# Cross-attention and feed-forward on 8 cores: context gathered transposed, rows stacked by head group, maxima interleaved from the third pass

### Which function is being tuned?

```python
# x (4,1024,512), ctx (4,2048,512), mask (4,1,1,2048); 16 heads of 32; keys with mask == 0 get -inf
q, k, v = ln(x) @ Wq.T + bq, ctx @ Wk.T + bk, ctx @ Wv.T + bv
attn = softmax(where(mask == 0, -inf, q @ k.T / sqrt(32)))
x = x + (attn @ v) @ Wo.T + bo
x = x + tanh(ln(x) @ w1 @ w2 @ w3 + bias)
```

### Which lines change?

Host side, the context is laid out so that a gathered tile arrives transposed, the columns of Wq and Wk are permuted so that one head group is 128 consecutive rows, and w1 and w2 are one tensor. In the kernel the context is split into its high and low part from the gathered tile by ScalarE and GpSimd, without transposes; each block of a head group is stacked by one transfer (12 for `qs` and 12 for `ks`, before 24 and 24); the loads of wv and w3 are issued behind the first stacks, mask and constants from ScalarE's queue. The maxima begin after the third of the 96 passes, 26 of them and one transpose among the passes, in banks of their own. The constants have one column less and one product gives row numbers. Further, the low part of the first three head groups of the attention is made by GpSimd, the denominators are used from their bank, and two tiles of the output projection stand ahead of the branch for further keys.

```diff
-    c[:NT, C_FIRST:C_FIRST + P] = t[:, None] * P
...
+    c[:, C_ROW:C_ROW + P] = t[:, None] * P + np.arange(P)[None, :]
...
-        AHEAD = 14
-        RATE = 3.2
+        AHEAD = 10
+        RATE = 3.8
...
-        ALONE = 27
-        BEHIND = 2
+        ALONE = 3
...
-                if u >= 3 and u % 2:
-                    steps.append(("den", (u - 3) // 2, 0))
+                if u >= 4 and u % 2 == 0:
+                    steps.append(("den", (u - 4) // 2, 0))
...
-            todo.append(("weigh", UNITS - 1, 0))
-            return todo + [("den_unit", UNITS - 2, 0), ("den_unit", UNITS - 1, 0)]
...
+            return todo + [("den", PAIRS - 1, 0), ("den_unit", UNITS - 2, 0), ("den_unit", UNITS - 1, 0), ("weigh", UNITS - 1, 0)]
...
+        TAKE = {("weigh", 6, 0): 0, ("weigh", 10, 0): 1, ("den", 5, 0): 2}
+        SPREAD = {("scores", 8, 0): 0, ("scores", 12, 0): 1, ("den", 5, 0): 2}
+        HIGH_A = {9: 0, 13: 1, 15: 2}
...
+        def nat_bank(turn):
+            return turn % 2 if turn < TURNS_BEFORE else 4 + turn % 2
+        WF_BANK = (2, 3, 6, 7)
...
-        STACKED = (slice(0, 1), slice(1, HG))
-        def stack(eng, dst, parts, sources, done, groups_):
+        BLOCKS = len(Q_PARTS)
+        STACKED = 16 * BLOCKS
+        def stack(eng, dst, parts, sources, done, m):
             for block_, part in enumerate(parts):
-                for g in range(4):
-                    eng.dma_start(dst[block_ * DK:(block_ + 1) * DK, :, :].bitcast(F32).rearrange("r (m g) n -> r m g n", g=4)[:, groups_, g, :],
-                                  sources[part][g * DK:(g + 1) * DK, groups_, :].bitcast(F32)).then_inc(done, 16)
+                eng.dma_start(dst[block_:TERMS:BLOCKS, 4 * m:4 * m + 4, :].bitcast(F32),
+                              sources[part][:, m, :].bitcast(F32)).then_inc(done, 16)
...
-                    sp.dma_start(x_sb[:, :, :], x.rearrange("(t p) d -> p t d", p=P)).then_inc(x_in, 16)
-                sp.dma_start(w1_raw[:, kc, :], w1[:, kc, :]).then_inc(w12_in[kc], 16)
-                sp.dma_start(w2_raw[:, kc, :], w2[:, kc, :]).then_inc(w12_in[kc], 16)
-                if kc == 0:
-                    sp.dma_start(mask_sb[:, :], mask).then_inc(mask_in, 16)
-                    sp.dma_start(const[:, :], const_in).then_inc(const_ld, 16)
+                    sp.dma_start(x_sb[:, :, :], x).then_inc(x_in, 16)
+                sp.dma_start(pair_raw[:, kc, :, :], w12[kc, :, :, :]).then_inc(w12_in[kc], 16)
...
-            sp.dma_start(wq_raw[:, :, :], wq).then_inc(wq_in, 16)
+            for half in range(2):
+                sp.dma_start(wq_raw[:, 2 * half:2 * half + 2, :], wq[:, 2 * half:2 * half + 2, :]).then_inc(wq_in[half], 16)
             sp.dma_start(bqkv_c[:, :], bqkv).then_inc(bqkv_in, 16)
             sp.dma_start(wk_raw[:, :, :], wk).then_inc(wk_in, 16)
-            sp.dma_start(wv_raw[:, :, :], wv).then_inc(wv_in, 16)
-            sp.dma_start(bo_b[:, :], bo.partition_broadcast(P)).then_inc(bo_in, 16)
-            sp.dma_start(w3_raw[:, :, :], w3).then_inc(w3_in, 16)
...
+            sp.dma_start(qs[MASK_ROW:MASK_ROW + 1, :, :].bitcast(F32).rearrange("p h (a n) -> p (h a) n", n=P),
+                         ones[0:1, :].bitcast(F32).unsqueeze(1).to_broadcast([1, H * QT, P])).then_inc(qs_rows, 16)
...
-            sp.wait_ge(q_l, 1)
-            stack(sp, qs, Q_PARTS, (qst_hi, qst_lo), q_stacked[0], STACKED[0])
-            sp.wait_ge(ctxT_ps, GT)
-            sp.dma_start(qs[MASK_ROW:MASK_ROW + 1, :, :].bitcast(F32).rearrange("p h (a n) -> p (h a) n", n=P),
...
-            for part in range(2):
-                stack_k(0, part)
-            for part in range(2):
-                sp.wait_ge(k_stacked[part], 16 * 12)
-            sp.dma_start(x_late[:, :, :], x.rearrange("(t p) d -> p t d", p=P)).then_inc(x_again, 16)
+            stack_q(0)
+            sp.dma_start(wv_raw[:, :, :], wv).then_inc(wv_in, 16)
+            stack_q(1)
+            stack_k(0, 0)
+            stack_q(2)
+            stack_k(0, 1)
+            sp.dma_start(w3_raw[:, :, :], w3).then_inc(w3_in, 16)
+            stack_q(3)
+            stack_k(0, 2)
+            stack_k(0, 3)
+            sp.dma_start(bo_b[:, :], bo.partition_broadcast(P)).then_inc(bo_in, 16)
+            for m in range(HG):
+                sp.wait_ge(k_stacked[m], STACKED)
+            sp.dma_start(x_late[:, :, :], x).then_inc(x_again, 16)
...
-            w12_high(0, range(KC))
-            w12_low(0, range(2))
...
-            w12_low(0, range(2, KC))
-            w12_high(1, range(KC))
-            w12_low(1, range(KC))
-            w12_high(2, range(KC))
+            w12_high(0, range(KC))
...
-            w12_low(2, range(KC))
-            w12_high(3, range(KC))
+            w12_low(0, range(KC))
+            for kc in range(1, KC):
+                w12_high(kc, range(KC))
+                w12_low(kc, range(KC))
...
-                if m >= 1:
-                    for j in ((0, 1), (2, 3), ())[m - 1]:
-                        pe.wait_ge(ctx_in[j], 16)
-                        transposes(4 + j, lambda c: ctx_sb[:, j, c * P:(c + 1) * P]).then_inc(ctxT_ps, 1)
-            pe.wait_ge(wk_l, KC)
-            pe.wait_ge(ctxT_l, GT)
...
+                pe.wait_ge(p12_l, m + 1)
+                for left, right in ((wk_hi, ctxT_hi), (wk_hi, ctxT_lo), (wk_lo, ctxT_hi)):
+                    if m == 0 and right is ctxT_lo:
+                        pe.wait_ge(ctxT_l, GT)
+                    for kc in range(KC):
+                        if m == 0 and left is wk_hi and right is ctxT_hi:
+                            pe.wait_ge(ctxT_h, GT)
+                            pe.wait_ge(wk_h, kc + 1)
+                        if m == 0 and left is wk_lo:
+                            pe.wait_ge(wk_l, kc + 1)
...
+                if what == "nat" and p == 0:
+                    pe.wait_ge(q_stacked[n], STACKED)
+                    pe.wait_ge(k_stacked[n], STACKED)
...
-            more(pe, groups, hint)
+                out_proj(0, early)
+                out_proj(1, early)
+            early, late = range(HG - 1), range(HG - 1, HG)
             def out_proj(t, groups_):
...
+            pe.wait_ge(wo_l, KC)
+            out_proj(0, early)
+            out_proj(1, early)
+            more(pe, groups, hint)
...
+            act.dma_start(mask_sb[:, :], mask).then_inc(mask_in, 16)
+            act.dma_start(const[:, :], const_in).then_inc(const_ld, 16)
...
-            def raw_p12(m):
-                act.wait_ge(p12_ps, m + 1)
-                A.activation(w12_raw[:, m, :], ps[:, m, :], ACT.Copy, accum_out=row_sum[:, m:m + 1]).then_inc(p12_raw, 1)
...
+            for j in range(GT):
+                high_ctx(j)
+            act.wait_ge(bqkv_in, 16)
+            high_q(0)
             act.wait_ge(wk_in, 16)
             for kc in range(KC):
                 high(wk_hi[:, kc, :], wk_raw[:, kc, :], wk_h)
-            act.wait_ge(bqkv_in, 16)
-            high_q(0)
             high_q(1)
-            high_ctx(0)
-            high_ctx(1)
+            act.wait_ge(p12_sum, KC)
+            A.activation(minus_mean[:, :], row_sum[:, :], ACT.Copy, scale=-1.0 / D).then_inc(p12_mean, 1)
+            act.wait_ge(p12_mean, 1)
+            high_p12(0)
...
-            high_ctx(3)
+            high_p12(2)
+            high_p12(3)
             high_q(3)
...
+            for m in range(HG):
+                high_k(0, m)
             act.wait_ge(w3_in, 16)
             for kc in range(KC):
                 high(w3_hi[:, kc, :], w3_raw[:, kc, :], w3_h)
-            for m in range(HG):
...
-                    G.indirect_dma_start(dst[:, j, :], None, ctx, bass.IndirectOffsetOnAxis(ap=rows_i[:, n:n + 1], axis=0)
+                    G.indirect_dma_start(dst[:, j, :, :].rearrange("p a c -> p (a c)"), None, ctx, bass.IndirectOffsetOnAxis(ap=rows_i[:, n:n + 1], axis=0)
...
-            for kc in range(KC):
-                if kc == GATHER_AT:
-                    pool.wait_ge(rows_ready, 1)
-                    gather(0, ctx_sb)
-                low_chunk(wq_lo, wq_raw, wq_hi, wq_h, wq_l, kc)
+            pool.wait_ge(rows_ready, 1)
+            gather(0, ctxT_raw)
+            low(wq_lo, wq_raw, wq_hi, wq_h, wq_l)
+            for j in range(GT):
+                pool.wait_ge(ctxT_h, j + 1)
+                G.tensor_tensor(ctxT_lo[:, j, :, :], ctxT_raw[:, j, :, :], ctxT_hi[:, j, :, :].bitcast(F32), ALU.subtract).then_inc(ctxT_l, 1)
             low(wk_lo, wk_raw, wk_hi, wk_h, wk_l)
             low(wv_lo, wv_raw, wv_hi, wv_h, wv_l)
             low(w3_lo, w3_raw, w3_hi, w3_h, w3_l)
-            pool.wait_ge(q_l, HG)
-            pool.wait_ge(ctxT_ps, GT)
-            stack(G, qs, Q_PARTS, (qst_hi, qst_lo), q_stacked[1], STACKED[1])
...
+            LOW_A_AFTER = {5: 0, 6: 1}
+            def low_a(hg):
+                pool.wait_ge(a_h, hg + 1)
+                G.tensor_tensor(a_lo[:, hg, :], a_raw[:, hg, :], a_hi[:, hg, :].bitcast(F32), ALU.subtract).then_inc(a_l, 1)
```

(75 more changed lines are left out.)

246 lines of the change are left out of this document (122 added, 124 removed).

### Where does the old version spend its time?

How to read it: one execution, slowest core, us unless ns; L and a number is a source line. 1 busy time by engine, 2 the same in 40 slices (tenths; PEclk the granted TensorE clock), 3 DMA queues, 4 the chain that set the end, 5 groups by cost and what they waited for, 6 DMA issues and landing times.

```text
span 179.7 us, 2070 instructions; the slowest of 8 cores (173.4 to 179.7 us)
## 1 busy us (share of the span) xinstructions
PE 155.3 (86%) x736; PEld 103.1 (57%) x736; DVE 117.2 (65%) x214; ACT 78.7 (44%) x121; POOL 87.9 (49%) x64
## 2 busy tenths in 40 slices
PE   0399599699999939993999999999999995999991
PEld 0277378488888827872786444354443322888890
DVE  0435567899239105882589865694699896469962
ACT  2120229844695111120226896476477962111241
POOL 1011258990399970001396499778858740000071
PEclk9999759999999996999699999999999999999999
DMA  4799999812413699994604200000000002000014
GB/s 112 160 316 173 270 325 301 277 69 56 105 24 79 149 240 248 227 212 82 230 0 131 109 0 2 0 4 4 0 2 4 0 0 62 7 5 0 0 58 175
DMA packets 8592, 18.95 MB, mean 105 GB/s; under 512 B 1586, under 2 KB 2498, under 8 KB 7938
## 3 DMA queue, kind: packets, MB, share of 16 engines
q1 hardware_dynamic: 7490, 15.37, 31.8%
q0 software_dynamic: 1088, 3.41, 7.3%
HBM read 11.24 MB, written 1.05 MB: 68 GB/s over the span
## 4 chain that ended last, share of the span: by engine, by line
PE 54%; DMA 11%; SPq 8%; POOL 8%; issue 8%; ACT 5%; DVE 5%; POOLq 0%
PE ps L395 10%; PE ps L544 10%; DMA w_raw<-in_w 7%; PE ps L424 6%; PE ps L414 5%; PE ps L512 5%; PE ps L378 4%; PE ps L380 4%; PE ps L379 4%; PE ps L432 4%; SPq L280 3%; DMA ks<-kst_lo 3%; DVE m_run L952 3%; POOL wq_lo L817 3%; POOL sums L834 2%
## 5 line engine op out<-in xcount | busy, mean ns | idle before, releaser
L952 DVE TENSOR_REDUCE m_run<-ps 128x1 f32<-128x512 f32 x64 | 44.0, 691 | 27.0 <-PE ps L395 26.3
L834 POOL TENSOR_TENSOR sums<-prob 128x2048 f32<-128x2048 f32 x7 | 32.1, 4585 | 10.4 <-ACT prob L678 10.4
L678 ACT ACTIVATE prob<-ps 128x1024 f32<-128x1024 f32 x32 | 31.3, 1023 | 12.9 <-PE ps L414 12.6
L395 PE MATMUL ps<-ks,qs 97*128 97x512 f32 x64 | 27.8, 437 | 6.4 <-DMA ks<-kst_lo 3.0
L395 PEld LDWEIGHTS ps<-ks,qs 97*128 97x128 f32 x64 | 12.6, 198 | 20.7 <-DVE m_run L952 10.8
L414 PE MATMUL ps<-qs,ks 99*128 99x512 f32 x64 | 20.3, 411 | 0.0
L424 PE MATMUL ps<-prob,vals 128*32 128x512 f32 x128 | 17.0, 604 | 0.0
L878 POOL TENSOR_TENSOR y_out<-y_out,x 128x512 f32<-128x512 f32 x3 | 3.9, 1294 | 26.1 <-ACT y_out L793 26.1
L817 POOL TENSOR_TENSOR wf_lo<-wf_raw,wf_hi 128x512 fp32r<-128x512 f32 x4 | 5.1, 1284 | 22.0 <-ACT wf_hi L650 22.0
L456 PE MATMUL ps<-w_hi 128*128 128x512 f32 x16 | 7.1, 591 | 9.7 <-ACT w_hi L650 9.7
L414 PEld LDWEIGHTS ps<-qs,ks 99*128 99x128 f32 x64 | 11.3, 189 | 6.5 <-ACT prob L678 3.2
(11 more groups left out here) (137 smaller groups left out, 347.0 us busy)
## 6 DMA issues: line engine op xcount, KB each, us to landing
w_raw<-in_w SPq DMA_DIRECT2D x8, 256.0 KB, 8.3
qs<-qst_hi POOLq DMA_DIRECT2D x8, 192.0 KB, 6.6
ks<-kst_hi SPq DMA_DIRECT2D x8, 192.0 KB, 8.5
x_sb<-in_x SPq DMA_DIRECT2D x1, 1024.0 KB, 11.4
wq_raw<-in_wq SPq DMA_DIRECT2D x1, 1024.0 KB, 15.7
wk_raw<-in_wk SPq DMA_DIRECT2D x1, 1024.0 KB
wv_raw<-in_wv SPq DMA_DIRECT2D x1, 1024.0 KB
w_raw<-in_w SPq DMA_DIRECT2D x1, 1024.0 KB
```

Source lines behind the costliest of these rows:

```text
L395: M.matmul(ps[:, 4 + turn % 2, :], qs[0:MASK_ROW + 1, h, qt * P:(qt + 1) * P], ks[0:MASK_ROW + 1, h, :], start=True, stop=True).then_inc(n ...
L678: A.activation(prob[:, u % 4, 2 * half:2 * half + 2, :], ps[:, 2 * half:2 * half + 2, :], ACT.Exp, scale=SCALE).then_inc(exp_done, 1)
L834: G.tensor_tensor(sums[:, pair % 2, :, :], prob[:, u % 4, :, :], prob[:, u % 4 + 1, :, :], ALU.add).then_inc(sum_done, 1)
L952: V.tensor_reduce(dst, ps[:, 4 + turn % 2, :], AX, ALU.max).then_inc(nat_done, 1)
```

### How long did it take before?

| What | Value |
|---|---|
| Median of 3 runs | 178.0 us (177.95 to 180.26) |
| Profiled execution, span of its slowest core | 179.7 us |
| Spans of the 8 cores in it | 173.4 to 179.7 us |
| TensorE busy in that span | 155.3 us (86%), 736 matmuls |
| VectorE, ScalarE, GpSimd busy | 117.2, 78.7, 87.9 us |
| DMA | 8,592 packets, 18.95 MB |

### What was expected?

TensorE was taken to bound the kernel between query product and output projection, with gaps. Terms 1.7 + 6.0 + 2.5 - 1.7 = 8.5 us took 178.0 to 169.5 us, range 165.5 to 174.5 us.

### What happened to the run time?

Run time went down by 4.6%.

The changed kernel took 171.91 us (median of 6 runs, 169.23 to 173.82), the kernel before beside it 178.86 us (177.59 to 182.02). The ratio is 0.9535, 95% interval 0.9435 to 0.9636: faster by about 8.3 us, and 171.91 us is within the range of the prediction. The ratio leaves out executions that ran slow on one die or over 1.5% behind the fastest of their kernel, which is why it says more than the 7.0 us between the two medians. The profiled execution took 169.23 us, the shortest of the six; the span of its slowest core is 167.4 us, where the one of before had 179.7 us. So this pair of profiles lies 12.3 us apart, 4 us more than the times.

A forecast was written before the change was run, and what follows sets the result against it.

The forecast's parts named there:

- Transposes off TensorE and an earlier last weight chunk: Up to the query product: context transposes leave TensorE, 1.7 us; fewer, larger first loads shorten the 13.4 us transfer, 2.5 us.
- Stalls behind the stacks: After the key product: stacking by head group removes 3.0 us of key transfer and the 2.97 us wait, 6.0 us.
- Four maxima moved: Ahead of the first exponentials: four maxima save 1.7 us there and cost it again among the units, net zero.
- New waits: GpSimd makes the context's low parts before those of wk, ScalarE's high keys follow the later wv: 1.7 us lost.
- The case feared most, a late wv: Behind the first query stack: late wv delays high keys and key stacks by about 8 us; time about 177 us.
- The tail left as it is: From the last exponentials: the order changes, sums and products do not; no gain or loss counted.

The follow-up runs named there:

- the run with both halves of the middle put back: Changed kernel with wv and w3 issued early, key stacks held until all four groups of keys are there, old order of the maxima: 0.952 of the kernel before.

### Why was the prediction right?

The main cause of the 8.3 us: TensorE waits less for transfers in two stretches, the first stage and the stretch between the query product and the first scores. On the median core the query product ended at 38.1 instead of 42.2 us, 1.7 us of it because the context is no longer transposed on TensorE, and the stretch after it took 42.8 instead of 50.1 us, because two waits for stacked keys are gone (together 6.1 us of idle time on the median core) and with them the half clock behind them. Most of this does not come from starting the maxima early: with the old order of the maxima and the key stacks held until all keys were there, the changed kernel still came to 0.952 of the kernel before (0.951 as changed). The early order together with stacks by head group is worth 2.1 us, by that run against the one that shares its early loads of wv and w3 (0.952 against 0.940, on different chips). The run with the old order and the late stacks even released its first key stack later than the kernel before, which stacked its first head group as soon as it was there. What it still has of the new stacking is that 3 transfers stand in front of the first maximum instead of 12 for each operand (1.8 us to issue those of the keys instead of 7.8), 12 in all instead of 24, and that all query stacks are issued early and from SyncE. These were not taken apart.

Point by point:

- **Transposes off TensorE and an earlier last weight chunk, 1.7 + 2.5 us.** Right in size: 4.1 us at the end of the query product on the median core (8.1 us between the slowest cores of the two profiles). The reason given was wrong in one part. It was said to come from fewer, larger first loads and from holding wv and w3 back. With all of that undone and only the new layouts kept, the last matmul of the first product began at 23.1 us, as in the changed kernel (22.7). With the layouts undone too (x and weights in separated pieces of 2 KB, constants of 145 KB instead of 18 KB, wq in one transfer) it began at 27.5 us, and before the change at 26.1. Which of these counts wasn't tried apart.
- **Stalls behind the stacks, 6.0 us.** That TensorE stood idle for key stacks and no longer does was right; the size was too small, as the clock behind the stalls was not in it. One part of the reason was wrong: the maxima could start after a quarter of the keys in the kernel before too, whose first stack held one head group. It was 12 transfers, and its keys came late from ScalarE (first at 52.1 us). On the profiled core TensorE's weight loads were idle for 3.44 and 3.38 us in the two waits, and the granted clock was 0.50 in the 2 us from 68 us and again from 86 us. The three windows of 4 us behind the waits hold 10, 16 and 14 matmuls where undisturbed ones hold 19: 17 too few, at 0.23 us each 3.9 us, 0.7 us of it still idle, so about 3 us for the clock. The stretch gained 7.3 us, which also holds the four maxima taken out of it (0.9 us at 0.23 us each) and is net of the new waits. For the first wait the runs say what counts: under the old order TensorE has passes to run in front of the first maximum, and late key stacks cost it 0.8 to 0.9 us of idle time; under the early order they left it idle for 6.2 us and cost about 10. The second wait, at 81 us, was for keys too, those of the second to fourth head group: SyncE's own wait for them ended in the same moment, 84.0 us. GpSimd issued three quarters of the query stacks from 60 us, beside the keys, and in that time eight key transfers took SyncE 13.59 us to issue. With all query stacks issued from SyncE at 37 to 47 us and the keys still late, the second wait was gone. That the query stacks on GpSimd alone caused it is argued from these traces; the key transfers were halved in number as well, and no run isolates either.
- **Four maxima moved, net zero.** This step missed. It was reckoned by TensorE's 437 ns, both ways, but matmuls in a row start 0.23 us apart, and among the units VectorE is what is waited for (0.69 us for one maximum, TensorE's weight loads idle 13.9 us for it in all, 10.8 before). The units took 3.3 us longer, and with the four maxima back ahead of them 2.1 us less. The other 1.2 us stay open.
- **New waits, 1.7 us.** Near in size, but only in part for the reasons given: TensorE's weight loads waited 1.04 us for the low parts of w3, which was not named, and 0.63 us in front of the first maximum. The low parts of the context, made ahead of those of wk, held up nothing. When the changed kernel was run again the two waits were longer, 1.2 to 1.5 us for w3 on seven cores and 0.7 to 2.3 us for the first keys on six. The case feared most, a late wv, held ScalarE up for 3.8 us, and no wait of TensorE ends on it; issuing both loads early gave 0.940 against 0.951.
- **The tail left as it is.** A small miss: it became 1.2 us shorter, or 2.1 us counted from the last matmul ahead of the output projection. In the kernel before TensorE stood idle there for 0.1 to 3.2 us (2.0 on the median core), in the changed one not at all. With the branch put back ahead of the output projection, the idle time was back on seven of eight cores (1.5 to 2.2 us) and the tail took 26.7 instead of 24.9 us.
- **Not foreseen: a meeting of VectorE and GpSimd that the earlier head brought about.** The normalisation of x (0.54 us a tile) ended 0.9 us ahead of GpSimd's low parts of wq in the kernel before, on seven of eight cores, and 0.4 to 0.5 us ahead of them in the profile of the changed one. On 3 of 8 cores of the changed kernel, when it was run again, one of them took 5.8 us, and the query product began at 28.9 to 30.1 us instead of 25.3 to 26.7; the metric is the slowest core. Making GpSimd wait until x was normalised gave 0.934 instead of 0.951. The meeting is also the likely reason, though not shown, that undoing the whole first stage, which set the end of the query product back by 7.5 us in the trace, showed only 1.5 us in the time against the changed kernel: no normalisation took over 1.6 us in that run. (Against the changed kernel with the order of the loads alone put back, where three cores had the meeting, it is 3.3 us.) And it may be why the first pair of profiles differs by 12.3 us in span and the times by 8.3: the profiled execution, the shortest, had no meeting on any core.

That the sum came out at 8.5 against 8.3 us is partly luck. The stalls were worth more than reckoned and the tail gained what was put at nothing, while the units took 3.3 us back and the meeting a part that only the spread of the executions shows.

The Trainium skill, "TensorE: Matmul & The Clock Gate", section "What's actually happening", says that an idle array runs at 1.2 GHz and a busy one at 2.4 GHz. The trace agrees behind the waits: 0.50 of the clock and 10 matmuls in 4 us behind the idle stretch of 6.24 us, 1.00 and 19 in undisturbed windows of the same core. The 0.81 that the changed kernel had from 38 to 52 us with TensorE busy throughout is neither of the two.

### What carries over to other kernels?

Count the matmuls in a window next to a stall, not only the idle time: with the clock halved behind it, a 6.2 us wait set the first scores back by 9.3 us. When an early start of one engine's work hangs on a transfer, change both together: the order alone can turn a nearly harmless late transfer into the longest wait. And after a head gets faster, look again at which VectorE and GpSimd instructions now fall together, on every core, since the slowest sets the time.

### What did the runs show of the hardware?

A VectorE `tensor_scalar` on SBUF data, 0.54 us by itself, took 5.80 us when it began while GpSimd was issuing a gather that four subtractions on SBUF data followed: it ended behind the last of them, not behind the gather's issue (0.94 us) or the first subtraction (about 1.2 us, a quarter of the four's 4.93). On cores where it was done before the subtractions began it took 0.53 to 0.72 us. The gather's issue alone does not do it: with the subtractions held until x was normalised, a normalisation that began in the middle of the last gather's issue took 0.53 us (22.26 us, issue from 21.88 to 22.92).

SyncE's issue of one stack transfer took 0.51 to 0.68 us, in the run with both halves of the middle put back also at a DMA share of 1.06. In the kernel before, eight issues behind and beside 12 that GpSimd had made took 13.59 us, 1.7 us each.

What the tensor_scalar met stands in the kernel before at its normalisation of the attention, which read two SBUF operands, on every core, and is gone in the changed one, which reads one of them from its PSUM bank, also while GpSimd is adding (first before, then after):

```profile
135.22 4.59 POOL L834 TENSOR_TENSOR sums<-prob 128x2048 f32<-128x2048 f32 x1 [2.29 <-ACT prob L678]
135.96 4.39 DVE L992 SCALAR_TENSOR_TENSOR attn<-attn,n_b,den 128x512 f32<-128x512 f32 x1
```

```profile
110.12 4.57 POOL L840 TENSOR_TENSOR sums<-prob 128x2048 f32<-128x2048 f32 x1 [1.87 <-ACT prob L691]
112.62 0.75 DVE L997 SCALAR_TENSOR_TENSOR attn<-attn,n_b,ps 128x512 f32<-128x512 f32 x1
```

The Trainium skill, "SBUF — State Buffer", section "Who interferes with whom", describes a port pair that VectorE and GpSimd lock against each other, for VectorE instructions in a two-port mode or with two SBUF inputs. The durations agree, 5.80 and 4.39 us against 0.54 and 0.75, with one difference: the section "SBUF: two separate sides" has the lock held for one instruction, and here VectorE stayed blocked through four in a row.
